# Attention block on one core: the order of the first four items of each quarter, on TensorE and on VectorE

**Profiler page.** How to read it: one execution, slowest core, us unless ns; L and a number is a source line. 1 busy time by engine, 2 the same in 40 slices (tenths; PEclk the granted TensorE clock), 3 DMA queues, 4 the chain that set the end, 5 groups by cost and what they waited for, 6 DMA issues and landing times.

```text
span 3594.1 us, 66362 instructions
## 1 busy us (share of the span) xinstructions
PE 3432.2 (95%) x23852; PEld 1444.6 (40%) x23852; DVE 2759.7 (77%) x2791; ACT 1977.6 (55%) x2413; POOL 2741.4 (76%) x1407
## 2 busy tenths in 40 slices
PE   1899999999999999999999999999999999999996
PEld 1343444343444344344344434444444444444432
DVE  7688777777787777787777777878777777877771
ACT  1355655555555555555555555555555555565552
POOL 1377877887887887887787877887787788787775
PEclk9999999999999999999999999999999999999998
DMA  2011222122222212122112212122122122221212
GB/s 95 19 48 42 66 54 66 60 54 61 58 62 64 63 54 69 57 54 73 54 54 72 54 55 72 55 55 71 55 56 70 54 63 63 60 60 48 52 50 77
DMA packets 215376, 213.04 MB, mean 59 GB/s; under 512 B 122080, under 2 KB 122336, under 8 KB 215008
## 3 DMA queue, kind: packets, MB, share of 16 engines
q1 hardware_dynamic: 215008, 208.37, 20.7%
HBM read 173.15 MB, written 34.61 MB: 58 GB/s over the span
## 4 chain that ended last, share of the span: by engine, by line
PE 76%; DMA 11%; SPq 4%; DVE 4%; issue 3%; POOL 1%; ACT 1%; DVEq 0%; POOLq 0%; ACTq 0%
PE pv L515 22%; PE side L413 8%; PE side L414 8%; PE side L415 8%; PE tile L458 7%; PE tile L499 5%; PE tile L503 5%; PE tile L501 5%; DMA shift<-neg_rows 4%; DMA neg_rows<-neg_both 2%; DMA inverse_sums<-z_inv 2%; PE side L425 2%; SPq L336 2%; PE tile L524 2%; DMA z_cols<-z_rows 2%
## 5 line engine op out<-in xcount | busy, mean ns | idle before, releaser
L986 POOL TENSOR_TENSOR key_sums_all<-key_sums_all,prob_all 128x1024 f32<-128x1024 f32 x768 | 1813.3, 2361 | 482.1 <-ACT prob_all L657 450.3
L657 ACT ACTIVATE prob_all<-prob_all,exp_bias 128x1024 f32<-128x1024 f32 x1024 | 1173.3, 1146 | 1121.3 <-DVE prob_all L896 1113.3
L880 DVE TENSOR_REDUCE neg_max<-tile 128x2 f32<-128x1024 f32 x1024 | 1248.0, 1223 | 562.9 <-PE tile L458 561.7
L896 DVE TENSOR_TENSOR prob_all<-tile,shift 128x1024 f32<-128x1024 f32 x1024 | 1223.0, 1215 | 93.9 <-DMA shift<-neg_rows 77.1
L515 PE MATMUL pv<-prob_all,v 128*64 128x512 f32 x4096 | 938.8, 600 | 0.0
L515 PEld LDWEIGHTS pv<-prob_all,v 128*64 128x64 f32 x4096 | 272.0, 137 | 536.2 <-issue 515.1
L983 POOL TENSOR_TENSOR key_sums_all<-prob_all 128x1024 f32<-128x1024 f32 x128 | 303.0, 2367 | 235.1 <-ACT prob_all L657 235.0
L458 PE MATMUL tile<-k_hi,q_hi 64*128 64x512 f16 x2048 | 412.8, 400 | 34.0 <-DVE neg_max L880 13.1
L499 PE MATMUL tile<-q_hi,k_hi 64*128 64x512 f16 x2048 | 391.7, 379 | 22.5 <-DVE prob_all L896 22.3
L501 PE MATMUL tile<-q_lo,k_hi 64*128 64x512 f16 x2048 | 391.5, 379 | 0.0
L503 PE MATMUL tile<-q_hi,k_lo 64*128 64x512 f16 x2048 | 391.5, 379 | 0.0
(11 more groups left out here) (107 smaller groups left out, 3317.1 us busy)
## 6 DMA issues: line engine op xcount, KB each, us to landing
shift<-neg_rows SPq DMA_DIRECT2D x256, 256.0 KB, 4.1
denom<-inverse_sums SPq DMA_DIRECT2D x256, 128.0 KB, 2.9
x_res<-in_x SPq DMA_DIRECT2D x128, 256.0 KB, 4.5
out_y<-y_tile SPq DMA_DIRECT2D x128, 256.0 KB, 3.5
x_norm<-in_x SPq DMA_DIRECT2D x58, 512.0 KB, 3.8
z_cols<-z_rows SPq DMA_DIRECT2D x256, 2.0 KB, 2.1
prob_all<-in_L_conv_qkv_w SPq DMA_DIRECT2D x3, 1024.0 KB, 12.3
o_hi<-in_x SPq DMA_DIRECT2D x4, 512.0 KB, 5.3
```

The source lines that it names most:

```text
L657: act.activation(prob[u % SLOTS], prob[u % SLOTS], ACT.Exp, bias=exp_bias[:, 0:1], scale=SCALE).then_inc(s_exp, 1)
L880: dve.tensor_reduce(neg_max[qh][:, :, j, kh], bank[:], AX_X, ALU.max, negate=True).then_inc(s_maxed, 1)
L896: dve.tensor_tensor(prob[u % SLOTS], bank[:], shift[qh][:], ALU.add).then_inc(s_sub, 1)
L986: pool.tensor_tensor(acc, acc, prob[u % SLOTS], ALU.add).then_inc(s_pool, 1)
```

**Starting point.**

| | before |
|---|---|
| time, median of three | 3611.74 us |
| profiled execution, its own time | 3595.97 us |
| its span | 3594.1 us |
| TensorE busy | 3432.2 us, 95% of the span |
| TensorE busy from 1000 to 2000 us | 991.69 us, clock 1.00 |
| VectorE busy | 2759.7 us, 77% |
| ScalarE busy | 1977.6 us, 55% |
| GpSimd busy | 2741.4 us, 76% |
| L458 (maxima) idle before it on the matmul engine | 34.0 us |
| starts of matmuls over 512 columns, one after the other | 0.21 to 0.22 us apart |

**Computes.**

```python
h = group_norm(x, norm_w, norm_b)                                  # x: (16, 512, 32, 32)
qkv = jnp.einsum('oc,bcl->bol', qkv_w, h.reshape(B, C, L)) + qkv_b[None, :, None]
q, k, v = ...                                                      # (B, 8, 1024, 64) each
attn = jax.nn.softmax(jnp.einsum('bnqd,bnkd->bnqk', q, k) * hd ** (-0.5), axis=-1)
h = jnp.einsum('bnqk,bnkd->bnqd', attn, v)
h = jnp.einsum('oc,bcl->bol', proj_w, h.reshape(B, C, L)) + proj_b[None, :, None]
return h.reshape(B, C, H, W) + x
```

**Change tried.** In each quarter the first maximum moves behind the first two score tiles, in the order in which TensorE makes them and in the order in which VectorE drains them. TensorE keeps a wait of quarter 0, ahead of the first score tile. The number of instructions and the tiles that they use stay as they are.

```diff
@@ TensorE, pair()
                 for p in range(PERIODS):
                     u = 4 * p
-                    maximum(t, par, p, 0, qkv)
+                    if p == 0:
+                        pe.wait_ge(s_maxed, t.at(2 * LT, MAXES_AHEAD - 2))
                     pe.wait_ge(s_sub, t.at(2 * LT, u + 2))
                     scores(t, par, u, tiles[1])
...
                     scores(t, par, u + 1, tiles[2])
+                    maximum(t, par, p, 0, qkv)
 
                     side_of(t, 2 * p)
@@ VectorE, pair()
                 for p in range(PERIODS):
                     u = 4 * p
-                    maximum(t, p, 0, qkv)
                     if p == 1 and before:
                         inverses(t - 1)
                     shifted(t, u, tiles[1])
                     shifted(t, u + 1, tiles[2])
+                    maximum(t, p, 0, qkv)
                     maximum(t, p, 1, qkv)
```

**Forecast.** TensorE was taken to bound the kernel; stalls of 0.2 + 1.5 + 2.3 + 0.2 = 4.2 us a step, less some 0.4, over about 62 steps add 235 us to 3612: 3840 us forecast, range 3730 to 3900.

**After the run.** Change in run time: +4.7%.

The kernel after the change takes 3784.77 us, the median of four runs (3765.79 to 3789.18), against 3613.97 us (3602.81 to 3618.97) before, measured beside it: a ratio of 1.0467, 95% interval 1.0423 to 1.0511. It is 171 us slower. The profiled execution took 3783.17 us, with a span of 3781.3 us and a mean clock of 0.985 (before: 3595.97 us, 3594.1 us, 0.991).

What follows compares the result with a forecast made beforehand.

Steps and rivals of the forecast that it cites:

- TensorE bounds the kernel: Whole kernel: TensorE is busy 99% of the time in the middle, so its own stalls add to the end nearly one for one.
- A clean quarter: Quarter without a DMA wait: the reduction of maximum 0 ends near 2015.85, and maximum 1 stalls by 0.1 to 0.3 us.
- Quarter 1 stalls by 1.5 us: Quarter 1: VectorE waits for the sums first, drains start only at 2013.70, the reduction ends near 2017.2; maximum 1 stalls 1.5 us.
- Quarter 2 stalls by 2.3 us: Quarter 2: drains wait for the shift until 2027.78, the reduction ends near 2031.3; maximum 1, due about 2028.9, stalls 2.3 us.
- the shift hangs on the maximum 1 of the quarter before, so the wait recurs: Drains' wait for the shift, mean 1.37 us, about once a step: claimed to recur instead of being outrun.
- Some 0.4 us of small stalls: Each step: some 0.4 us of small stalls fall into the new ones and are taken off the 4.2 us sum.

**Why the prediction was right, and which step missed.**

The main cause is this. Two maxima share one PSUM tile, so TensorE can issue maximum 1 only once VectorE has reduced maximum 0, and the change puts that reduction behind two drains of score tiles. The drains themselves wait, in quarter 1 behind the inversion of the softmax sums, and in quarter 2 (a little in quarter 0) for the shift, the maxima that come back by DMA. TensorE, which had idled 34.0 us ahead of its maxima, idles 191.9 us there, and the kernel went from 3614.0 to 3784.8 us. With only VectorE's order changed it took 3805.0 us, with only TensorE's 3647.5 us, against 3601.7 us before, measured beside these two.

Point by point. A step is one of the kernel's 64 rounds, and a stall is what TensorE waits ahead of maximum 1 beyond the usual distance:

- TensorE bounds the kernel, so that its stalls add nearly one for one. Right. A step became 2.99 us longer, the wait of maximum 1 grew by 3.13 us in it, and the 187 us between the two profiled spans are 62.6 such steps of the 64.
- A clean quarter, whose drains wait for no DMA, stalls by 0.1 to 0.3 us. Right for quarter 3, 0.18 us. Quarter 0 stalled by 0.38 us, where the sum had 0.2 for each, and it was not clean: in 47 of 53 steps its drains waited for the shift, which the prediction looked for in quarter 2 alone.
- Quarter 1 stalls by 1.5 us, because the drains wait for the sums. Right: 1.68 us. With the inversion of the sums moved behind the reduction of maximum 0, 0.18 us of it was left.
- Quarter 2 stalls by 2.3 us, because the drains wait for the shift. This is the term that missed: it measured 0.89 us in the full change. With the change in quarter 2 alone it measured 2.31 us, so the sum of durations was right for that quarter by itself.
- The step that failed is the reason given for adding the two: "the shift hangs on the maximum 1 of the quarter before, so the wait recurs". Its data need maximum 1, but what held it back was something else. SyncE issues the shift's first DMA behind those that spread the inverted sums (the denominators), and the landing of the shift depends on when the sums were inverted: that DMA left 5.84 us after the inversion in the kernel before, 6.01 us in the one after, and 6.02 us with the inversion moved later, but 1.95, 0.58 and 4.17 us after its own data were ready. A stall of TensorE in quarter 1 comes after the sums and leaves the landing where it is; the shift is then late by that much less. The change in quarter 1 alone cost 79 us and in quarter 2 alone 152 us, but the whole change only 171 us. With the change in quarter 2 alone and the shift's DMAs issued ahead of the denominators', quarter 2's stall fell from 2.31 to 0.30 us (and the kernel took 4033 us, since the late denominators made a new stall of 5.4 us). When the inversion was moved later in the full change, the stall went from quarter 1 to quarter 2 and grew there to 4.48 us, and the kernel took 4018 us.
- Some 0.4 us of small stalls fall into these. About right: the 0.33 us that TensorE had lost between maximum 1 and the PV matmuls of quarter 2 are gone.

The sum was 4.2 - 0.4 = 3.8 us a step and measured 2.99 us. Quarter 2 was 1.4 us too much, and 0.6 us went the other way: 0.2 us each in quarters 0 and 1, 0.2 us of the clock and 0.1 us of small stalls. So 3840 us was forecast and 3785 us measured: direction and mechanism held, one term was mis-sized by a false dependency, and that the forecast came this near is partly luck, since its errors cancelled in part.

The prediction left out one cost, the clock. In the full change the PV matmuls of a quarter took over 4 us in 9 of 212 cases between 300 and 3300 us, up to 5.3 us, where they took 3.6 us in every case before. That is about 0.2 us a step on the mean.

**What to carry to other kernels.**

Before a long operation is put ahead of a short one in an engine's program order, look at who waits for what moves back, and compare the slack of that wait with what now stands in between, the waits for DMAs included. Here the reduction of maximum 0 had been over 2.7 us before maximum 1 was issued; two drains (2.3 us) and a first score tile that is ready 0.4 us later than maximum 0 was just fill that, and with a wait for a DMA ahead of the drains nothing is left. Where two stalls of a step are to be added, find out first what the later one hangs on. If it is an event ahead of the first stall, they overlap; an engine that issues the DMAs of several chains in its program order makes such dependencies, and they stand in the timeline of its DMA issues and not in the semaphores of the one transfer.

**What the runs showed of the hardware.**

TensorE's granted clock fell to half behind some of the new stalls. In the kernel with the change in quarter 2 alone TensorE stood idle for 4.28 us and then ran at a clock of 0.50, the 1.2 GHz level, before it was granted 1.00 again. Its timeline (start, duration), where each pair of lines should be compared by its starts:

```profile
942.62 0.62 PE L458 MATMUL tile<-k_hi,q_hi 64*128 64x512 f16 x2 [4.28 <-DVE neg_max L883]
943.02 0.63 PE L499 MATMUL tile<-q_hi,k_hi 64*128 64x512 f16 x2
943.45 0.63 PE L501 MATMUL tile<-q_lo,k_hi 64*128 64x512 f16 x2
...
944.87 5.49 PE L515 MATMUL pv<-prob_all,v 128*64 128x512 f32 x16
...
950.53 0.38 PE L499 MATMUL tile<-q_hi,k_hi 64*128 64x512 f16 x2
950.75 0.38 PE L501 MATMUL tile<-q_lo,k_hi 64*128 64x512 f16 x2
```

A window of the same stretch (busy time of each engine, then the granted clock, 0.50):

```profile
944.00:946.00 2.00, 2.00 (x10) 0.55 (x8) 2.00 (x3) 0.02 (x1) 1.90 (x1) 0.50 0.00 0
```

The starts are 0.43 us apart at 943 us and 0.22 us at 950 us; the sixteen PV matmuls, over in 3.6 us at full clock, take 5.4 us. The Trainium skill ("TensorE: Matmul & The Clock Gate", section "Back-to-back issue gap") has, for isolated matmuls over N columns, about N/1.2 ns from start to start at the lower clock and N/2.4 + 2.5 ns at the higher, which gives estimates of 427 and 216 ns for 512 columns; this trace agrees, with 0.43 and 0.22 us. The about 131 ns that the same section has for 512 columns in a sustained stream is not met here: in the stream of this kernel the starts stay 0.21 to 0.22 us apart. Behind a stall the clock did not fall each time: in the full change, distances of 2.5 to 2.7 us from the last side matmul to maximum 1 were followed by slow PV matmuls in nine cases (4.3 to 5.3 us) and by fast ones (3.6 us) in others.
